# The head of a one-layer tower in another order, K by halves, and two loads issued from ScalarE's queue

## The edit

The loads of the ids and of the projection's first half are issued from ScalarE's queue, ahead of cols, instead of from SyncE's. ScalarE splits three chunks of V's weight ahead of x1T and the fourth behind it, and all of K's weight before it scales V. K is scaled by its factor and the softmax's 1/sqrt(512) together, and goes through copy, turn and bias in two halves, into two other banks. The products of V and the output weight are interleaved with K's turn, the scores and the softmax. The mean of the attention's output is summed from two products instead of from a prepared mean. The second turn of x2 stands inside unit 0's sum; two splits and the copy of h2 change places with the router's steps. Declarations of semaphores and of small tiles are left out.

```diff
-        weight_sum, attn_mean = ps_t[:, 1, P:P + 1], ps_gu[:, 2, 0:1]
+        weight_sum, attn_sum = ps_t[:, 1, P:P + 1], ps_gu[:, 2, 0:1]
+        k_bank = [ps_t[:, 0, 0:HW], ps_x[:, 0:HW]]
...
         @block.sync
         def _(sp):
-            sp.dma_start(ids_sb[:], ids).then_inc(ids_in, 16)
             sp.dma_start(embT_sb, embT).then_inc(embT_in, 16)
-            for n in range(2):
-                sp.dma_start(proj_half[n], projT[n]).then_inc(proj_in[n], 16)
+            sp.dma_start(proj_half[1], projT[1]).then_inc(proj_in[1], 16)
             for part, (dst, landed) in enumerate(((wv, wv_in), (wq, wq_in), (wk[:], wk_in))):
                 sp.dma_start(dst, wqkvT[part]).then_inc(landed, 16)
...
         @block.scalar
         def _(act):
 
+            act.dma_start(ids_sb[:], ids).then_inc(ids_in, 16)
+            act.dma_start(proj_half[0], projT[0]).then_inc(proj_in[0], 16)
             act.dma_start(cols_sb[:], cols).then_inc(cols_in, 16)
 
...
             act.activation(embT_sq, embT_sb, ACT.Square).then_inc(embT_squared, 1)
             act.wait_ge(consts, 2)
             act.activation(ident_r[:], ident[:], ACT.Copy).then_inc(ident_ready, 1)
-            qkv_hi(0, wv_in, range(DC))
+            qkv_hi(0, wv_in, range(3))
             def turned_hi_half(dst, n, source, ready):
                 act.wait_ge(source, n + 1)
...
 
             turned_hi_half(x1T_hi, 0, x1_turned, x1T_hi_ready)
             turned_hi_half(x1T_hi, 1, x1_turned, x1T_hi_ready)
+            qkv_hi(0, wv_in, range(3, DC))
             qkv_hi(1, wq_in, range(DC))
+            qkv_hi(2, wk_in, range(DC))
             act.wait_ge(scales_ready, 1)
             qkv_scaled(0)
-            qkv_hi(2, wk_in, range(DC))
             qkv_scaled(1)
-
             act.activation(gate_part(slot_hi, 0)[:, :, 0, HALF:], gate_w, ACT.Copy).then_inc(gate_split, 1)
-            split_hi(0, 0)
-            split_hi(0, 1)
-            qkv_scaled(2)
+            act.wait_ge(k_scale_ready, 1)
+            act.wait_ge(qkv_done, 3)
+            for n in range(2):
+                act.activation(qkv[:, 2, half_cols[n]], ps_gu[:, 2, half_cols[n]], ACT.Copy,
+                               scale=k_scale).then_inc(qkv_ready, 1)
 
             def vo_half(n):
                 act.wait_ge(vo_done, n + 1)
                 act.activation(vo[:, half_cols[n]], vo_bank[n], ACT.Copy,
                                accum_out=vo_sum[:, n:n + 1]).then_inc(vo_ready, 1)
 
+            split_hi(0, 0)
+            split_hi(0, 1)
             split_hi(0, 2)
+            act.wait_ge(softmax_step, 1)
+            act.activation(prob[:], scores, ACT.Exp, bias=nmax).then_inc(exp_ready, 1)
             split_hi(0, 3)
             vo_half(0)
-            act.wait_ge(softmax_step, 2)
-            act.activation(prob[:], scores, ACT.Exp, bias=nmax, scale=SCALE).then_inc(exp_ready, 1)
             vo_half(1)
             split_hi(1, 0)
...
             split_hi(2, 0)
             split_hi(2, 1)
-            split_hi(2, 2)
-            act.wait_ge(h2_ready, 2)
-            act.activation(h2_hi, h2[:], ACT.Copy).then_inc(h2_hi_ready, 1)
             act.wait_ge(router_step, 2)
             act.activation(expd[:, 0:EXPERTS], logits[:, 0:EXPERTS], ACT.Exp, bias=lmax,
...
                 if u == 0:
+                    split_hi(2, 2)
                     split_hi(2, 3)
+                    act.wait_ge(h2_ready, 2)
+                    act.activation(h2_hi, h2[:], ACT.Copy).then_inc(h2_hi_ready, 1)
                 split_hi(u + SPLIT, 0)
                 if u > 0:
...
+            dve.tensor_scalar(k_bias, cols_sb[:, BQKV + 2 * DC:BQKV + 3 * DC], SCALE, None, ALU.mult).then_inc(k_bias_ready, 1)
             for n in range(2):
                 dve.wait_ge(projected, n + 1)
...
 
             dve.tensor_scalar(u2[:, 1:2], u2[:, 0:1], LN_EPS, var, ALU.mult, ALU.add).then_inc(scale_step, 1)
             qkv_lo(1, wq_in, (0, 2))
-            qkv_lo(2, wk_in, (0,))
+            qkv_lo(2, wk_in, (0, 2))
             add_bias(0, ps_gu[:, 0], v_turned, v_ready)
-            qkv_lo(2, wk_in, (2,))
-            add_bias(1, ps_gu[:, 1], q_turned, q_ready)
+            dve.wait_ge(scales_ready, 1)
+            dve.tensor_scalar(k_scale, k_x1, SCALE, None, ALU.mult).then_inc(k_scale_ready, 1)
+            dve.wait_ge(rows_in, 16)
+            for n in range(2):
+                dve.scalar_tensor_tensor(out=hb[:, half_cols[n]], in0=ps_h[n], scalar=s_h, in1=rows_sb[:, half_cols[n]],
+                                         op0=ALU.mult, op1=ALU.add, accum_out=hb_sum[:, n:n + 1]).then_inc(hb_ready, 1)
             dve.wait_ge(gate_split, 1)
             dve.tensor_tensor(gate_part(slot_lo, 0)[:, :, 0, HALF:], gate_w,
                               gate_part(slot_hi, 0)[:, :, 0, HALF:].bitcast(F32),
                               ALU.subtract).then_inc(gate_split, 1)
-            dve.wait_ge(scales_ready, 1)
-            dve.wait_ge(rows_in, 16)
-            for n in range(2):
-                dve.scalar_tensor_tensor(out=hb[:, half_cols[n]], in0=ps_h[n], scalar=s_h, in1=rows_sb[:, half_cols[n]],
-                                         op0=ALU.mult, op1=ALU.add, accum_out=hb_sum[:, n:n + 1]).then_inc(hb_ready, 1)
-            split_lo(0, 0)
             dve.wait_ge(hb_ready, 2)
             dve.tensor_scalar(hb_mean, hb_sum[:, 0:1], hb_sum[:, 1:2], 1.0 / D, ALU.add, ALU.mult).then_inc(hb_meaned, 1)
-            add_bias(2, ps_gu[:, 2], k_turned, k_ready)
-
+            add_bias(1, ps_gu[:, 1], q_turned, q_ready)
+            dve.wait_ge(k_bias_ready, 1)
+            for n in range(2):
+                two = slice(2 * n, 2 * n + 2)
+                dve.wait_ge(k_turned, n + 1)
+                dve.tensor_tensor(qkvT[:, 2, two], k_bank[n].rearrange("p (c v) -> p c v", v=P),
+                                  k_bias[:, two, None].to_broadcast([P, 2, P]), ALU.add).then_inc(k_ready, 1)
+
+            split_lo(0, 0)
+            dve.wait_ge(scored, 1)
+            dve.tensor_reduce(nmax, scores, AX.X, ALU.max, negate=True).then_inc(softmax_step, 1)
             split_lo(0, 1)
-            split_lo(0, 2)
-            dve.wait_ge(scored, 1)
-            dve.tensor_reduce(lowest, scores, AX.X, ALU.max, negate=True).then_inc(softmax_step, 1)
-            dve.wait_ge(softmax_step, 1)
-            dve.tensor_scalar(nmax, lowest, SCALE, None, ALU.mult).then_inc(softmax_step, 1)
-            split_lo(0, 3)
             dve.wait_ge(prob_turned, 1)
             dve.tensor_scalar(probT[:], ps_t[:, 0, 0:P], count[:], None, ALU.mult).then_inc(probT_ready, 1)
-            dve.wait_ge(vo_ready, 2)
-            dve.tensor_scalar(vo_mean, vo_sum[:, 0:1], vo_sum[:, 1:2], 1.0 / D, ALU.add, ALU.mult).then_inc(vo_summed, 1)
+            split_lo(0, 2)
             dve.wait_ge(weighed, 1)
             dve.reciprocal(rinv, weight_sum).then_inc(softmax_step, 1)
+            dve.wait_ge(softmax_step, 2)
+            dve.tensor_scalar(rinv_d, rinv, 1.0 / D, None, ALU.mult).then_inc(softmax_step, 1)
+            split_lo(0, 3)
 
             def attended_half(n):
...
             dve.wait_ge(hb_meaned, 1)
-            dve.scalar_tensor_tensor(out=h2_mean, in0=attn_mean, scalar=rinv, in1=hb_mean, op0=ALU.mult,
+            dve.scalar_tensor_tensor(out=h2_mean, in0=attn_sum, scalar=rinv_d, in1=hb_mean, op0=ALU.mult,
                                      op1=ALU.add).then_inc(h2_meaned, 1)
             dve.wait_ge(h2_meaned, 1)
...
             split_lo(1, 0)
+            split_lo(1, 1)
 
             dve.memset(routing, NO_EXPERT).then_inc(router_step, 1)
...
                                      in1=rows_sb[:, GB:GB + EXPERTS], op0=ALU.mult, op1=ALU.add).then_inc(routed, 1)
             dve.wait_ge(routed, 2)
             dve.tensor_reduce(lmax, logits[:, 0:EXPERTS], AX.X, ALU.max, negate=True).then_inc(router_step, 1)
-            split_lo(1, 1)
             split_lo(1, 2)
             dve.wait_ge(lexp_ready, 1)
...
 
             pe.wait_ge(wo_in, 16)
             pe.wait_ge(v_ready, 1)
+
+            def value_out(n, c):
+                return pe.matmul(vo_bank[n], qkvT[:, 0, c], wo[:, c, half_cols[n]], start=(c == 0), stop=(c == DC - 1))
+
+            value_out(0, 0)
             for n in range(2):
-                for c in range(DC):
-                    ins = pe.matmul(vo_bank[n], qkvT[:, 0, c], wo[:, c, n * D // 2:(n + 1) * D // 2],
-                                    start=(c == 0), stop=(c == DC - 1))
-                    if n == 0 and c == 1:
-                        turn_part(2, k_turned)
-                ins.then_inc(vo_done, 1)
-                if n == 0:
-
-                    pe.wait_ge(q_ready, 1)
-                    pe.wait_ge(k_ready, 1)
-                    for c in range(DC):
-                        ins = pe.matmul(scores, qkvT[:, 1, c], qkvT[:, 2, c], start=False, stop=(c == DC - 1))
-                    ins.then_inc(scored, 1)
+                pe.wait_ge(qkv_ready, 3 + n)
+                if n == 1:
```

(46 more changed lines are left out.)

## The program it belongs to

```python
h = rms_norm(rms_norm(emb_table[ids], norm_weight) @ proj_weight.T)      # (1, 2048, 512)
q, k, v = split(layernorm(h) @ w_qkv.T + b_qkv)                          # one head, 512 wide
h = h + softmax(q @ k.T / sqrt(512)) @ v @ w_out.T + b_out
x = layernorm(h)
routing = softmax(x @ gate_w.T + gate_b) + expert_bias                   # 8 experts, the best 2 count
out = sum over e of (silu(x @ w_gate[e].T) * (x @ w_up[e].T)) @ w_down[e].T * comb[:, e]   # inner width 704
return h + out
```

## The kernel as it stood

| | before |
|---|---|
| time, median of 3 runs | 148.88 us |
| the profiled execution's own time | 148.02 us |
| span of its profile | 146.5 us |
| TensorE busy (matmul) | 135.1 us, 92% |
| VectorE busy | 120.8 us, 82% |
| ScalarE busy | 101.6 us, 69% |
| granted TensorE clock, mean | 0.992 |

### Profiler output for the unedited kernel

One profiled execution on the slowest core, in us unless ns is written; L12 is line 12 of the kernel. 1 busy time (PEld: TensorE's weight loads), 2 busy tenths in 40 slices (PEclk: granted clock), 3 DMA queues, 4 the chain that ended last, 5 costly groups with the idle time before them and its releaser, 6 DMA issues.

```text
span 146.5 us, 2572 instructions
## 1 busy us (share of the span) xinstructions
PE 135.1 (92%) x899; PEld 126.2 (86%) x899; DVE 120.8 (82%) x181; ACT 101.6 (69%) x172; POOL 3.4 (2%) x14
## 2 busy tenths in 40 slices
PE   7889997889899999999999999999999999999750
PEld 2676775769799999999999999999999999999650
DVE  2779697886999999999999999999999999710350
ACT  3248459459999689887999889989776879300340
POOL 2000400001000000000000000000000000000000
PEclk9999999999999999999999999999999999999996
DMA  3999999993099899999899999999999940394097
GB/s 95 411 430 348 402 438 418 424 431 166 0 354 345 268 354 385 345 371 335 301 397 388 331 388 289 332 391 329 370 329 323 404 185 0 96 313 168 15 314 244
DMA packets 9067, 44.76 MB, mean 306 GB/s; under 512 B 848, under 2 KB 4960, under 8 KB 5472
## 3 DMA queue, kind: packets, MB, share of 16 engines
q1 hardware_dynamic: 8912, 44.58, 81.1%
q10 hardware_dynamic: 144, 0.02, 0.1%
HBM read 40.41 MB, written 4.19 MB: 305 GB/s over the span
## 4 chain that ended last, share of the span: by engine, by line
PE 75%; DMA 11%; ACT 6%; issue 3%; DVE 1%; SPq 1%; DVEq 0%; ACTq 0%
PE ps_gu L807 38%; PE ps_x L842 11%; PE ps_acc L842 11%; DMA raw<-gate_up 8%; ACT slot_hi L323 4%; PE ps_gu L857 4%; PE ps_t L818 3%; DMA raw<-projT 3%; PE ps_x L701 1%; PE ps_t L857 1%; PE ps_acc L741 1%; PE ps_acc L701 1%; PE ps_t L751 1%; PE ps_gu L741 1%; DVE x L588 0%
## 5 line engine op out<-in xcount | busy, mean ns | idle before, releaser
L323 ACT ACTIVATE slot_hi<-raw 128x704 fp32r<-128x704 f32 x64 | 46.7, 785 | 4.5 <-DMA raw<-gate_up 4.3
L449 DVE TENSOR_TENSOR slot_lo<-raw,slot_hi 128x1408 fp32r<-128x1408 f32 x26 | 41.1, 1624 | 0.0
L807 PE MATMUL ps_gu<-slot_hi,x1T_hi 128*128 128x352 f32 x120 | 39.9, 332 | 0.6 <-ACT slot_hi L323 0.6
L807 PE MATMUL ps_gu<-slot_lo,x1T_hi 128*128 128x352 f32 x120 | 38.8, 323 | 0.0
L807 PE MATMUL ps_gu<-slot_hi,x1T_lo 128*128 128x352 f32 x120 | 38.8, 323 | 0.0
L440 DVE TENSOR_TENSOR slot_lo<-raw,slot_hi 128x768 fp32r<-128x768 f32 (+1 forms) x32 | 26.1, 886 | 0.3 <-ACT slot_hi L325 0.3
L325 ACT ACTIVATE slot_hi<-raw 128x768 fp32r<-128x768 f32 (+1 forms) x32 | 23.0, 783 | 4.7 <-DMA raw<-down 4.7
L807 PEld LDWEIGHTS ps_gu<-slot_hi,x1T_hi 128*128 128x128 f32 x120 | 22.5, 188 | 1.4 <-ACT slot_hi L323 0.8
L807 PEld LDWEIGHTS ps_gu<-slot_lo,x1T_hi 128*128 128x128 f32 x120 | 22.6, 188 | 0.0
L807 PEld LDWEIGHTS ps_gu<-slot_hi,x1T_lo 128*128 128x128 f32 x120 | 22.5, 188 | 0.0
L842 PE MATMUL ps_acc<-slot_hi,interT_hi 128*128 128x256 f32 x44 | 12.6, 286 | 0.0
(11 more groups left out here) (167 smaller groups left out, 204.1 us busy)
## 6 DMA issues: line engine op xcount, KB each, us to landing
raw<-gate_up SPq DMA_DIRECT2D x16, 1408.0 KB, 8.6
raw<-down SPq DMA_DIRECT2D x8, 1408.0 KB, 8.7
raw<-wqkvT SPq DMA_DIRECT2D x3, 1024.0 KB, 8.9
out<-raw SPq DMA_DIRECT2D x6, 512.0 KB, 4.6
raw<-projT SPq DMA_DIRECT2D x2, 512.0 KB, 4.4
wo<-woT SPq DMA_DIRECT2D x1, 1024.0 KB, 13.6
out<-raw SPq DMA_DIRECT2D x3, 256.0 KB, 2.4
rows_sb<-rows SPq DMA_DIRECT2D x1, 264.0 KB, 11.7
```

Source lines behind the costliest of these rows:

```text
L323: act.activation(gate_part(slot_hi, u)[:, k, :, 0:HALF], gate_raw(u, k), ACT.Copy).then_inc(hi_done, 1)
L449: dve.tensor_tensor(slot_lo[:, u % SPLIT, :].rearrange("p (c n) -> p c n", n=HALF + EXPERTS)[:, 2 * k:2 * k + 4, 0:HALF], raw[:, u % RAW, ...
L807: ins = pe.matmul(ps_gu[:, 2 * (u % 2) + g, 0:HALF], x[:, c], w[:, c, g, 0:HALF], start=(c == 0 and n == 0), stop=(c == DC - 1 and n == 2))
```

## On the chip

The edit cost 4.0% of the run time.

| | before | after |
|---|---|---|
| time, median of 6 runs | 149.05 us | 154.75 us |
| ratio after to before, 95% interval | | 1.0398, [1.037, 1.0425] |
| the profiled execution's own time | 148.02 us | 154.25 us |
| span of its profile | 146.5 us | 152.5 us |
| TensorE, VectorE, ScalarE busy | 135.1, 120.8, 101.6 us | 137.6, 120.9, 101.4 us |

What follows compares the result with a forecast made beforehand. The prediction took the head to be bound by a chain between TensorE, ScalarE and VectorE; gains of 1.4 us (K, attention) and 0.7 us (router) less 0.5 us (start) gave 148.9 to 147.3 us, range 146.0 to 148.5.

Steps and rivals of the forecast that it cites:

- The base of the sum: From about 40 us on TensorE runs almost without a gap, so an earlier arrival there comes off the end nearly whole.
- The failed step: Kernel start: cols land near 5.9 us, the projection starts about 0.9 us late, 0.5 us of it left at QKV.
- The attention: Up to x2's first half: K copied earlier in halves, values complete near 27.9 us, averaging off the chain; gain about 1.4 us.
- The router: TensorE's 0.56 us stand at 39.48 us: one VectorE split moves earlier, ScalarE's exponential comes sooner; gain about 0.7 us.
- The sum: Whole kernel: 1.4 + 0.7 - 0.5 = 1.6 us gained, 148.9 to 147.3 us.
- The chance of 0.04 for slower: Whole kernel: slower 0.04, beside 0.53 for faster by over 1% and 0.43 for within 1%.
- bad case: Cols and both projection halves land late, start loses 2.5 us, ScalarE's splits delay the exponential, router gain lost: 149.9 us.

## Review

### Why the prediction was wrong

The main cause of the measured outcome: the loads of the ids and of the projection's first half were moved to ScalarE's queue, ahead of cols (24 KB of operands that the scaling of embT needs), and cols then landed at 9.75 us instead of about 2.5 us. VectorE scaled embT at 9.84 us instead of 4.43 us, and TensorE began its first real work, the projection, at 10.59 us instead of 5.81 us. With these loads moved alone the kernel took 154.54 us against 149.18 us (ratio 1.0396), as much as with the whole change (154.75 against 149.05 us, ratio 1.0398); with them put back and the new order kept it took 148.8 against 149.18 us.

**The base of the sum held.** The prediction said that from about 40 us on TensorE hardly waits, so that a shift of the head reaches the end. The start's 5.97 us, less 0.73 and 0.64 us, plus 0.86 us, are 5.46 us, and the first gather product, near the end of the kernel, is 5.46 us late (125.87 against 120.41 us). Another 0.5 us of the profiles' 6.0 us arises behind it, and its cause stays open.

**The failed step: the landing of cols "near 5.9 us", a start lost of 0.5 us.** The prediction had cols behind 512 KB that share the bandwidth with the projection's other half, which is true. It counted neither the weights of V, Q and K that SyncE issues behind that half nor the packets, and so mis-sized the landing by 3.9 us. In fact the two queues shared by packets: from 7 to 8 us, 55 packets of 8 KB of SyncE's weights went beside 56 packets of 192 bytes of cols, 0.42 against 0.01 MB. Cols landed 2.7 us after the projection's first half. That half was itself late: it landed at about 7.06 us instead of 5.67 us, so the projection would have started near 7.2 us even with cols in time (an estimate: before the change it started 0.14 us behind this landing), 1.4 us later than before, where 0.9 us had been forecast. It started 4.78 us later (10.59 us). Of the 0.4 us that the prediction gave back up to the V projection, as V's split no longer holds up x1T, 0.25 us came.

Two runs show that the weights' stream is the reason and cols only its victim. With cols issued first it landed 3.0 us after its issue, but the projection's half, then last on that queue, landed 7.7 us after its own, at about 9.3 us. The projection started 1.16 us earlier than in the changed kernel, its products ran slower by about as much, and the time stayed at 154.93 us. With the weights held back until cols had landed, cols took 4.7 us, and the kernel took 150.6 us (ratio to the kernel before 1.0092 instead of 1.0398), though the weights came later. A run with V's weight in packets of 2 KB did not settle more: embT was scaled 1.1 us earlier, but the stream of the weights had a hole, and the time was 154.23 us.

**A term that was missing: TensorE's clock.** The prediction took the projection's products at their rate of before. After standing 4.22 us TensorE did the first eight in 3.40 us instead of 1.97 us, 1.43 us of the start's 5.97 us. With 12 more products of zeros in the gap it stood 1.41 us, the eight took 1.99 us, and the first gather product came 1.67 us earlier, 1.4 us of it from the faster products. The kernel then took 153.84 us, with an interval that overlaps that of the changed kernel, so this rests on the traces. The profile of the changed kernel records a granted clock of 1.00 in this stretch, its products say otherwise; that of the loads moved alone records 0.50, 1.2 GHz, from 10.6 to 14.3 us, where the first eight took 3.78 us. How much the clock costs varies: the sixteen products of the projection took 4.96 us in the changed kernel's profile and 5.98 to 6.58 us in three others in which TensorE had stood 2.69 to 4.54 us, against 3.53 us before.

**The attention, "gain about 1.4 us": half of it.** The prediction let K be copied earlier and in halves and took the averaging step off the chain. K's copy no longer waits behind the weight splits, and the averaging step is off the chain. But the start of x2's first half gained 0.73 us on the V projection (0.71 us with the new order alone). From the first value product to the end of the last TensorE took 6.1 us (28.20 to 34.30 us), not 5.9 us, against 6.24 us before; behind it x2 started after 1.41 us, not 1.1 us, against 2.23 us before. Those two are 0.96 us of gain, and 0.23 us of it was lost in the stage ahead, from the V projection to the first value product, which grew from 10.05 to 10.28 us: its first four products took 1.47 us instead of 1.20 us.

**The router, "gain about 0.7 us": right, and then given back.** One VectorE split was moved out of the router's steps, and ScalarE's exponential came sooner. The turn of unit 0's result gained 0.64 us. What the prediction did not follow is the ScalarE work that had been put behind the first silu, one weight split and the copy of h2: it delayed the second silu, VectorE waited 0.76 us for it, and TensorE stood 0.84 us ahead of unit 3 of the gate/up weights, where it had not stood before. In the new order with the loads of before, moving only the 0.62 us copy of h2 further back cut that stand from 0.85 to 0.31 us.

**The sum.** The new order alone took 148.8 against 149.18 us, ratio 0.9958 [0.9916, 1.0], which the times alone can't tell from no gain. In its trace it is worth 1.0 us at the first gather product, 0.27 us of which are loads that happened to land earlier, where 2.1 us had been forecast. The chance of 0.04 for slower rested on the size of one landing, which was not bounded by any row of the trace before, and its bad case lost 2.5 us at the start, less than half of the 5.97 us. That case doesn't quite add up either: 148.9 + 2.5 - 1.4 are 150.0 us, not 149.9.

### What to carry to other kernels

Before a load is put on a second queue, ask what is small, needed early and stands last there, and how large the packets on the other queue are: beside a stream of 8 KB packets, 24 KB in 192-byte packets (one for each of 128 partitions) cost about as much time as the megabyte that 128 packets of the stream hold, an estimate from the equal counts. Putting the small operand first was not enough here (154.93 us), as the next load on its queue then became the late one. What helped was to leave the small operand alone on its queue, with the loads of the first products on the other in the order in which they are needed (148.8 us with the new order), or to hold the big stream back (150.6 us); the 0.4 us that issuing one load takes are little against the 5.4 us by which the scaling of embT came later here. And a longer wait of TensorE can cost twice: once as time, and once more in the products behind it, if the clock falls meanwhile (1.43 us here).

### What the runs showed of the hardware

- Two queues that both had work shared the DMA engines by packets, not by bytes, while one held 8 KB packets: 51 to 51 and 55 to 56 with almost only 192-byte packets on the other, 33 to 34 with 4 KB packets (0.27 to 0.14 MB). With 2 KB packets on the first queue the counts were 44 to 48 in one microsecond and 148 to 66 in the next, which is not explained here. With the first queue running dry the second passed 196 packets in a microsecond.
- TensorE's clock can be low where the record says 1.00: eight 128x256 products took 3.40 us at a recorded 1.00 in the changed kernel, 3.75 us at a recorded 0.50 in the one with cols first, and 1.97 us at a recorded 1.00 in the kernel before. That it was the clock in the first of these is inferred from the products.
- A wait of 2.11 us ahead of the projection, after work from 0.91 to 5.09 us with 0.15 us of idle time in it, was followed by eight products in 3.55 us (granted clock 0.52); in the kernel before, 0.73 us of waiting left them at 1.97 us, and with the gap filled by products of zeros 1.41 us left them at 1.99 us.
